# An attention and mixture-of-experts kernel: the order of x's loads, of two low parts on GpSimd, and of the final sum

### Which function is being tuned?

```python
# x (4, 512, 512), ctx (4, 512, 256)
t = layernorm(x)
q = ctx @ Wq.T + bq; k = ctx @ Wk.T + bk           # D = 128
x = x + t @ swapaxes(softmax(q @ k.T), -1, -2)
y = layernorm(x).reshape(2048, 512)
scores = sigmoid(y @ gate.T)                        # 8 experts
sel = top_k(scores + expert_bias, 2)                # two experts a row
for each row, for each selected e (bf16):
    r = y * score_e
    out_r = (silu(r @ w1[e].T) * (r @ w3[e].T)) @ w2[e].T
out = (silu(y @ sw1.T) * (y @ sw3.T)) @ sw2.T       # shared part, hidden 256
x = x + out + (both out_r of the row)
```

### What does the change do?

SyncE no longer loads a batch's context, x and transposed x as one group; the loads of x for batches 1 and 2 are issued one behind the other, that of batch 3 ahead of the third context. GpSimd computes two low parts of x for the last batch ahead of four row scatters. In the tail, six shared down products are formed first, then the gathered results of these six tiles are added, and from the seventh on each product is followed by its own addition. For the tiles in `BOTH` (0 to 3, 14 and 15) TensorE adds both gathered results, and VectorE only adds the bank.

```diff
-        AHEAD = 4
+        BOTH = (0, 1, 2, 3, G - 2, G - 1)
...
-            def load_rows(b):
+            def load_ctx(b):
                 if b >= 1:
                     sp.wait_ge(proj_done, 2 * b)
                 sp.dma_start(ctx_sb[:, :, :], ctx_rows[b]).then_inc(ctx_in, 16)
-                if b == 0:
-                    sp.wait_ge(bqk_in, 32)
+
+            def load_x(b):
                 sp.dma_start(x_sb[:, b * T:(b + 1) * T, :], x_rows[b]).then_inc(x_in[b], 16)
 
             def load_xt(b):
                 if b >= 1:
                     sp.wait_ge(xlo_ready, T * b)
                 sp.dma_start(xt_sb[:, :, :], xt_rows[b]).then_inc(xt_in, 16)
 
-            load_rows(0)
+            load_ctx(0)
+            sp.wait_ge(bqk_in, 32)
+            load_x(0)
             load_xt(0)
...
-            for b in range(1, B):
-                load_rows(b)
-                load_xt(b)
-                if b == 2:
-                    sp.dma_start(sw13_sb[:, :, :], sw13_t.rearrange("(c p) n -> p c n", p=P)).then_inc(sw_in, 16)
+            load_ctx(1)
+            load_x(1)
+            load_x(2)
+            load_ctx(2)
+            load_xt(1)
+            load_x(3)
+            load_ctx(3)
+            load_xt(2)
+            sp.dma_start(sw13_sb[:, :, :], sw13_t.rearrange("(c p) n -> p c n", p=P)).then_inc(sw_in, 16)
+            load_xt(3)
...
             for g in range(G):
-                sp.wait_ge(final_ready, g + 1)
+                if g in BOTH:
+                    sp.wait_ge(sum_ready, g + 1)
+                else:
+                    sp.wait_ge(final_ready, sum(h not in BOTH for h in range(g + 1)))
                 sp.dma_start(out_rows[:, g, :], x_sb[:, g, :]).then_inc(stored, 16)
...
             shifts(3)
+            x_lo(3, 0, 2)
             send_rows(0, 2, T)
-            x_lo(3, 0, T)
+            x_lo(3, 2, T)
...
             for g in range(G):
                 dve.wait_ge(sd_done, g + 1)
-                nc.vector.tensor_tensor(x_sb[:, g, :], x_sb[:, g, :], SY[g % len(SY)][:, :], ALU.add).then_inc(sum_ready, 1)
+                ins = nc.vector.tensor_tensor(x_sb[:, g, :], x_sb[:, g, :], SY[g % len(SY)][:, :], ALU.add)
+                ins.then_inc(sum_ready, 1)
                 dve.wait_ge(sum_ready, g + 1)
-                dve.wait_ge(gathered[g], 16)
-                nc.vector.tensor_tensor(x_sb[:, g, :], x_sb[:, g, :], yg_sb[:, 1, g, :], ALU.add).then_inc(final_ready, 1)
+                if g not in BOTH:
+                    dve.wait_ge(gathered[g], 16)
+                    nc.vector.tensor_tensor(x_sb[:, g, :], x_sb[:, g, :], yg_sb[:, 1, g, :], ALU.add).then_inc(final_ready, 1)
...
             def add_rows(g):
                 pe.wait_ge(gathered[g], 16)
-                nc.tensor.matmul(SY[g % len(SY)][:, :], ident_b[:, :], yg_sb[:, 0, g, :],
-                                 start=False, stop=True).then_inc(sd_done, 1)
+                for k in range(TOPK if g in BOTH else 1):
+                    mm = nc.tensor.matmul(SY[g % len(SY)][:, :], ident_b[:, :], yg_sb[:, k, g, :],
+                                          start=False, stop=(k == 1 or g not in BOTH))
+                mm.then_inc(sd_done, 1)
...
-            for g in range(G + AHEAD):
-                if g < G:
-                    shared_down(g)
-                if g >= AHEAD:
-                    add_rows(g - AHEAD)
+            for g in range(len(SY)):
+                shared_down(g)
+            for g in range(len(SY)):
+                add_rows(g)
+            for g in range(len(SY), G):
+                shared_down(g)
+                add_rows(g)
```

### What does the profiler show before the change?

The page is one execution under the profiler, slowest core; times in us unless marked ns, Lnnn a source line. Parts: engine busy times, 40 slices in busy tenths (PEclk is TensorE's granted clock), DMA queues, the critical chain, the costliest instruction groups (busy, mean ns, idle before and its releaser), DMA issues.

```text
span 269.6 us, 4032 instructions
## 1 busy us (share of the span) xinstructions
PE 237.2 (88%) x1128; PEld 151.2 (56%) x1137; DVE 174.8 (65%) x451; ACT 112.0 (42%) x215; POOL 134.8 (50%) x167
## 2 busy tenths in 40 slices
PE   6779998689747997989999998998999999999970
PEld 2234773457333784866858786644445445777740
DVE  0366839880498887996827862357677676218886
ACT  2295624652323898351377221344545444200000
POOL 3049940783026689977279850026677677600000
PEclk9999999999958999999999999999999999999997
DMA  3951980399400922394025992789989982029964
GB/s 117 323 225 15 309 185 2 101 284 290 107 0 29 246 82 84 52 179 167 2 102 118 178 336 61 98 176 165 172 177 165 204 166 73 23 90 338 375 257 187
DMA packets 52084, 42.19 MB, mean 156 GB/s; under 512 B 30302, under 2 KB 42079, under 8 KB 52064
## 3 DMA queue, kind: packets, MB, share of 16 engines
q1 hardware_dynamic: 35808, 26.70, 34.3%
q0 software_dynamic: 9808, 14.95, 25.3%
q10 hardware_dynamic: 6448, 0.29, 2.8%
HBM read 29.14 MB, written 14.88 MB: 163 GB/s over the span
## 4 chain that ended last, share of the span: by engine, by line
POOL 24%; DMA 20%; DVE 20%; PE 18%; issue 13%; ACTq 1%; ACT 1%; SPq 1%; POOLq 1%; DVEq 0%
DMA x_sb<-x_dram 14%; POOL pairs_y L482 9%; POOL rows_x L417 9%; DVE stat L703 3%; POOL xtl_sb L427 2%; PE bank L1209 2%; PE bank L1172 2%; DVE ptl_sb L732 2%; PE bank L1174 2%; PE bank L1173 2%; DVE stat L820 2%; DVE x_sb L817 2%; DMA rows_x<-xs_sb,slot_i 1%; DMA pairs_y<-ye_sb,dest_i 1%; DMA bqk_sb<-bk_dram 1%
## 5 line engine op out<-in xcount | busy, mean ns | idle before, releaser
L482 POOL DMA_INDIRECT pairs_y<-ye_sb,dest_i x39 | 39.3, 1008 | 37.1 <-DVE dest_i L935 25.9
L1209 PE MATMUL bank<-w_sb,xs_sb 128*128 x151 | 39.3, 379 | 1.0 <-DMA xs_sb<-rows_x 0.7
L417 POOL DMA_INDIRECT rows_x<-xs_sb,slot_i x32 | 32.3, 1009 | 12.0 <-issue 8.6
L1085 PE MATMUL bank<-ptl_sb,xth_sb 128*128 128x512 f32 (+1 forms) x72 | 28.9, 401 | 2.7 <-POOL xtl_sb L427 1.4
L940 DVE TENSOR_TENSOR he_sb<-ge_sb,bank 128x256 bf16<-128x256 f32 x39 | 16.4, 420 | 18.7 <-ACT ge_sb L650 17.6
L650 ACT ACTIVATE ge_sb<-bank 128x256 f32<-128x256 f32 x39 | 14.9, 383 | 29.7 <-PE bank L1209 23.9
L703 DVE BATCH_NORM_STATS2 stat<-x_sb 128x6 f32<-128x512 f32 x16 | 9.9, 679 | 25.9 <-DMA x_sb<-x_dram 25.9
L1087 PE MATMUL bank<-pth_sb,xtl_sb 128*128 128x512 f32 (+1 forms) x72 | 26.5, 368 | 0.0
L1086 PE MATMUL bank<-pth_sb,xth_sb 128*128 128x512 f32 (+1 forms) x72 | 26.4, 367 | 0.0
L1225 PE MATMUL bank<-w_sb,het_sb 128*128 x76 | 22.9, 381 | 1.4 <-DVE het_sb L945 1.2
L1009 PE MATMUL bank<-qk_sb 128*128 128x512 f32 x32 | 17.0, 656 | 7.0 <-ACT p_sb L503 6.1
(11 more groups left out here) (193 smaller groups left out, 541.2 us busy)
## 6 DMA issues: line engine op xcount, KB each, us to landing
x_sb<-x_dram SPq DMA_DIRECT2D x4, 1024.0 KB, 10.8
xt_sb<-x_t_dram SPq DMA_DIRECT2D x4, 1024.0 KB, 5.4
w_sb<-w_t_dram POOLq DMA_DIRECT2D x8, 512.0 KB, 9.2
w_sb<-pairs_y SPq DMA_DIRECT2D x16, 256.0 KB, 5.7
out_dram<-x_sb SPq DMA_DIRECT2D x16, 256.0 KB, 3.3
ctx_sb<-ctx_t_dram SPq DMA_DIRECT2D x4, 512.0 KB, 6.3
w_sb<-w_t_dram POOLq DMA_DIRECT2D x8, 256.0 KB, 9.8
rows_x<-wqk_sb SPq DMA_DIRECT2D x8, 136.0 KB, 5.0
```

Source lines behind the costliest of these rows:

```text
L417: pool.indirect_dma_start(out=rows_x, out_offset=bass.IndirectOffsetOnAxis(ap=slot_i[:, k, b * T + t:b * T + t + 1], axis=0), in_=rows_sb[ ...
L482: pool.indirect_dma_start(out=pairs_y, out_offset=bass.IndirectOffsetOnAxis(ap=dest_i[:, i:i + 1], axis=0), in_=ye_sb[:, i % YRING, :], in ...
L1085: nc.tensor.matmul(O[t % 2][:, m], xth_sb[:, c, cols], ptl_sb[:, c, m], start=(c == 0), stop=False)
L1209: mm = nc.tensor.matmul(HE[r][:, :], xet_sb[:, i % RING, c, :], w13_sb[:, bass.ds(experts[i], 1), c, :], start=(c == 0), stop=(c == NC - 1))
```

### What were the times without the change?

| | us |
|---|---|
| median of 3 runs | 270.62 (270.02 to 273.55) |
| the profiled execution's own time | 271.29 |
| its span in the profile | 269.6 |
| PE busy (TensorE matmuls) | 237.2 (88%) |
| DVE busy (VectorE) | 174.8 (65%) |
| POOL busy (GpSimd) | 134.8 (50%) |
| ACT busy (ScalarE) | 112.0 (42%) |

### What happened to the run time?

New time over old: 0.9658, so faster.

The changed kernel takes 261.95 us (median of 4 runs, 261.2 to 263.42), the kernel before beside it 271.11 us (median of 4). The ratio is 0.9658, with a 95% interval of 0.9618 to 0.9698: 9.3 us faster, 8.2 to 10.4. The profiled execution took 261.46 us with a span of 259.7 us. They differ from the quotient of the two medians by up to 0.15%, and gains in microseconds are worked out from the ratio.

What follows compares the result with a forecast made beforehand. VectorE was taken to set the tail's end before, TensorE its pace after. From 270.6 us, 3.8 for the tail and 8 for the front (9 less one) gave 258.8, put at 258.5; range 254 to 264, 8 times in 10.

Steps and rivals of the forecast that it cites:

- GpSimd's order: Two low parts of x computed ahead of GpSimd's row sends take away most of one 1.4 us wait: 1 us.
- The early x of the last batch: Front half: VectorE's waits for x and TensorE's 5.0 us score wait vanish, with the slow clock behind: 6 us.
- The early x of batch 2: From 40 to 60 us, TensorE idle for 4.3 us and VectorE 11 us late into that stretch: 2 us more.
- The tail: Final sum: VectorE's adds set the end; six fewer leave TensorE setting the pace, last add near 263.2: 3.8 us.
- The microsecond taken off for GpSimd: Front-half gain of 9 us taken down by one, since GpSimd's row sends run nearly as late as TensorE.

### Why the time fell by 9 us and not by 12

**The main cause of the measured 9.3 us is the early load of the last batch's x.** With that load alone moved (issued near 26 us, not near 52) the kernel took 266.64 us against 271.33, ratio 0.9842, a gain of 4.3 us (4.7 by the two medians). That is the largest of three parts, though the intervals do not set it far above the second. In the kernel before SyncE held this load back behind the waits of other loads, and it needed 19 us to land. VectorE, which takes its instructions in order, stood for 10.4 us at the statistics of this x, with the route's scores and the low parts of p behind them, and TensorE stood for 5.0 us waiting for the scores. The second cause is the tail, which is the final sum from TensorE's first shared down product to the end of VectorE's last add: on top of the loads it gave 3.4 us (263.02 us with both, 266.48 with the loads alone), and alone, on the kernel before, 2.2 (ratio 0.9918). The third, GpSimd's order, comes to 1.1 us by the medians of 263.02 and 261.95, which is within the noise.

The forecast was 258.5 us, in a range of 254 to 264. The direction and the range held; the steps did not all.

- **The early x of the last batch: right in kind, sized at 6 us, measured 4.3.** The forecast took the wait and the slow clock behind it to go away together. TensorE's 5.0 us wait for the scores went, but the next wait moved up. TensorE now waits 3.2 us for ScalarE's exponentials of the last batch (1.7 us before), since VectorE reaches their maxima only behind its own work on batch 2, and the clock falls again: 0.92 and 0.91 from 70 to 90 us, against 0.77 and 0.89. The Trainium skill, "TensorE: Matmul & The Clock Gate", Part 1, says that the throttled state is the default one and that activity releases it. By that rule a wait that only gets shorter can still cost clock, and the trace agrees: after the wait of 3.2 us the granted clock is 0.50 (1.2 GHz) from 79 to 81 us, as it was before from 76 to 82 us, from the last microsecond of the 5.0 us wait on.
- **The early x of batch 2: a misreading.** The forecast said that VectorE came 11 us late into the stretch from 40 to 60 us and put 2 us on it. Of the 25.9 us of waits for x 11.1 are the kernel's start, which the change leaves alone. The wait for this x was 4.4 us. In the changed kernel VectorE's maxima of batch 2 came 0.4 us earlier than before by the clock of the two traces, or 1.5 counted from the end of batch 1's softmax. With all the loads early the experts' first matmul came at 160.1 us in the trace, with only the last x early at 161.1, so this x and the somewhat earlier contexts together are worth about 1 us by the traces. In the times little of it can be seen: 266.48 us with all the loads early, 266.64 with only the last one. The two intervals leave room for more than a microsecond either way.
- **GpSimd's order: 1 us forecast, 1.1 measured but not clear of the noise, and not for the reason given.** One 1.4 us wait of TensorE for a low part was to go, and it went. But a wait of 1.0 us for the last batch's scores came in its place. What the forecast did not see is that the early loads let GpSimd reach its row sends 1.8 us before ScalarE had scaled the rows. The two low parts now fill that wait, and GpSimd comes to its next row scatters 0.7 us sooner (17.6 us from the same point, not 18.4). This part of the change alone, on the kernel before, was not tried.
- **The tail: 3.8 us forecast, 3.4 measured on top of the loads and 2.2 alone, for a reason that is half wrong.** The forecast began with VectorE setting the end over all sixteen tiles, 22 us of adds, so that six adds less would be the saving. But VectorE kept TensorE's pace, 1.61 us a tile, up to the twelfth tile, and only queued up behind it over the last five, because the last four tiles' results were added on TensorE 0.23 us apart. With the six adds taken away and the old order kept the kernel took 270.82 us, ratio 0.9994: no gain. The new order of the sum, in which each result follows its own product, leaves VectorE one add behind TensorE (256.5 to 257.3 us) where it was five tiles behind (260.4 to 267.1). But the order does not do it alone either. With the new order, and TensorE adding only one of the two gathered results of every tile, the kernel took 264.02 us, 2.1 us more than the changed one, so of the 3.4 us some 1.3 are the order's and 2.1 come only with the six tiles. A pair of traces in which the gathers came equally late splits such a loss: without the six tiles the tail was 1.8 us longer, about 0.7 of it the last tile's second add on VectorE and the rest on TensorE, which waited 2.8 us for gathers (1.9 with them) and ran at a lower clock behind its waits (0.83 over 10 us, against 1.00), though it had six matmuls fewer. What was luck is the size that the two main traces show: their 3.7 us for the tail lie so close to the forecast because the last scatter took 3.9 us to land in the one and 2.1 in the other. Where it landed alike, the new tail gained 3.0 to 3.5 us (early) or 1.8 to 2.2 (late).
- **The microsecond taken off for GpSimd** did not show as a loss of its own.

Added up in the order in which they were measured: 4.6 us for all the loads, 3.4 for the tail on top, 1.3 for GpSimd's order by the ratios (0.9706 less 0.9658), which is the 9.3 of the whole. The forecast of 12.1 us was 2.8 us more. Missing were 1.7 us of the last x (6 less 4.3), 1.7 of the x of batch 2 (2 less 0.3) and 0.4 of the tail. Against them stands the deduction of 1 us, which was not needed. The 0.3 us that GpSimd's order gave above its forecast cancel the 0.3 by which the forecast was rounded down. Each of these parts is uncertain by over a microsecond.

### What carries over to other kernels?

Before a wait summed over several times is priced, look where each of them lies: one of three here was the start of the kernel. An engine that has many adds to do is not the bound of a stretch if a wait for another engine stands ahead of each; what counts is how much work it has left when the other engine ends. And a wait that a change shortens is followed by the next one in the queue, so price the move up to that next wait, clock included. Two edits can be worth nothing or little apart and more together, as the order of the sum and the six tiles were here. And before two traces are subtracted, look whether a transfer that neither kernel controls landed alike in both.

### What was not expected of the hardware?

- Four short waits, of 1.4, 0.65, 0.4 and 0.3 us with single matmuls between them, were followed by a lower granted clock of TensorE: matmuls 0.43 us apart and not 0.23 for some 3 us. Three waits of 1.2, 0.4 and 0.3 us, with four matmuls behind the first and one behind the second, were not followed by that in the kernel that sums six tiles on TensorE, nor was a single wait of 0.7 us in the changed kernel.
- The same transfer takes very different times: the last batch's x, 1 MB, took 19.0 us to land when it was issued at 52.0 us, behind three other loads of SyncE and beside the experts' weights; 16.7 us when it was issued at 26.4 us right behind the x of batch 2; and 9.4 us in the changed kernel, issued at 26.5 us. Which neighbour costs how much was not separated.
- The last scatter of the expert results, started 0.6 us into the tail in every trace, landed by two sorts of time: 2.1 us in the traces of the changed kernel and of the new tail alone, 3.8 to 4.3 in four others, that of the kernel before among them. In the two that are left the first gather was issued as soon behind it as in the first two (2.3 us). The sort does not go with the edits: the old tail and the new one stand in both. That alone moves the first gather by nearly 2 us between the two main traces. What decides it is not shown.
